# A fused two-layer transformer step: slack between engines and a longer routing schedule in the attention across heads

### What is the reference?

```python
def attn_b(x, Wq, bq, Wdown, bdown, Wup, bup, Wout, bout):   # H, Dh = 16, 8
    q = x @ Wq + bq
    kv = ((x @ Wdown + bdown) @ Wup + bup).reshape(B, T, H, 2 * Dh)
    k, v = jnp.split(kv, 2, axis=-1)
    q, k = apply_rope(q), apply_rope(k)      # same rotation on both
    att = softmax(einsum('bthd,btgd->bthg', q, k) / sqrt(Dh))
    return einsum('bthg,btgd->bthd', att, v).reshape(B, T, D) @ Wout + bout

def ffn(x, gate_w, gate_b, w1, b1, w2, b2):
    ...
    topk_val, topk_idx = lax.top_k(x @ gate_w + gate_b, 2)
    ...
    return out + x

x = x + attn_a(layernorm(x)); x = x + ffn(layernorm(x))
x = x + attn_b(layernorm(x)); x = x + ffn(layernorm(x))
```

### What was edited?

In a slot, ScalarE copies queries, keys and values of tile T+2 right after the exponentials, where it copied those of tile T+3 at the slot's end. The routing of a group is spread over ten slots, from the statistics to the last send, and each step stands at least a slot behind the step that it needs; the loop gets two more slots. The normalised rows are added to X by ScalarE (`keep_scaled`, four activations over 128x128 that recompute X*(scale+1)+shift), after GpSimd has formed scale+1 (`keep_more`), where GpSimd had one addition over 128x512. VectorE's routing steps stand at fixed places behind the tile's work.

```diff
--- before.py
+++ after.py
@@ -122,6 +122,7 @@
         MEG = sb("MEG", [P, GT, 2])
         RSG = sb("RSG", [P, GT])
         SHG = sb("SHG", [P, GT])
+        RSG1 = sb("RSG1", [P, GT])
         IOTA_E = sb("IOTA_E", [P, NE])
         IOTA_J = sb("IOTA_J", [ROW_TILES, 1])
         DEST = sb("DEST", [P, TILES, 2], I32)
@@ -182,6 +183,7 @@
         r_g2 = sem("r_g2")
         r_pow = sem("r_pow")
         r_rstd = sem("r_rstd")
+        r_more = sem("r_more")
         r_xg = sem("r_xg")
         r_xg2 = sem("r_xg2")
         r_xadd = sem("r_xadd")
@@ -458,6 +460,7 @@
                 a.then_inc(r_var, 1)
 
         def route_deviation(pool, n):
+            wait(pool, r_xg, n)
             deviation(pool, n, MEG, RSG[:, :], SHG[:, :], r_var, r_pow, r_rstd)
 
         def route_normalize(act, n, par, T0, t):
@@ -583,6 +586,19 @@
             if i == 3:
                 dve.tensor_copy(POS[:, par, :, :], POSF[:, :, :]).then_inc(r_pos, 1)
 
+        def keep_more(pool, n):
+
+            wait(pool, r_xadd, n)
+            pool.wait_ge(r_rstd, n + 1)
+            pool.tensor_scalar(RSG1[:, :], RSG[:, :], 1.0, None, ALU.add).then_inc(r_more, 1)
+
+        def keep_scaled(act, n, T0):
+
+            act.wait_ge(r_more, n - GROUPS + 1)
+            for t in range(GT):
+                a = act.activation(row_at(X, T0 + t), row_at(X, T0 + t), ACT.Identity, scale=RSG1[:, t:t + 1], bias=SHG[:, t:t + 1])
+            a.then_inc(r_xadd, 1)
+
         def route_keep(eng, n, par, T0):
 
             eng.tensor_tensor(tiles_at(X, T0, GT), tiles_at(X, T0, GT), XG[:, par, :, 0, 0:D], ALU.add).then_inc(r_xadd, 1)
@@ -858,7 +874,7 @@
 
         def over_eights(slot):
 
-            for T in range(-3, TILES + 2 * GT + 2):
+            for T in range(-3, TILES + 3 * GT):
                 slot(T, T % RING, T // GT)
 
         def attb_load(sp):
@@ -882,20 +898,22 @@
             def slot(T, s, g):
                 if exists(T + 1):
                     products(T + 1, (s + 1) % RING)
-                if s % GT == 1 and 2 <= g + 2 < GROUPS:
-                    combine(pool, 0, g + 2, s // GT)
-                if s % GT == 3 and 1 <= g + 2 < GROUPS:
-                    group_deviation(pool, GROUPS + g + 2, s // GT)
-                if s % GT == 2 and routed(g - 1):
+                if s % GT == 0:
+                    if 1 <= g + 1 < GROUPS:
+                        group_deviation(pool, GROUPS + g + 1, (g + 1) % 2)
+                    if routed(g - 2):
+                        route_numbers(pool, GROUPS + g - 2, g % 2, GT * (g - 2))
+                    if 2 <= g + 2 < GROUPS:
+                        combine(pool, 0, g + 2, g % 2)
+                if s % GT == 1 and routed(g - 3):
+                    route_settle(pool, GROUPS + g - 3)
+                if s % GT == 3 and routed(g - 1):
+                    wait(pool, r_xadd, GROUPS + g - 1)
                     route_deviation(pool, GROUPS + g - 1)
-                    route_numbers(pool, GROUPS + g - 1, 1 - s // GT, GT * (g - 1))
-                if s % GT == 2 and routed(g - 2):
-                    route_settle(pool, GROUPS + g - 2)
-                    route_keep(pool, GROUPS + g - 2, s // GT, GT * (g - 2))
-                if s % GT >= 2 and routed(g - 2):
-                    route_send(pool, GROUPS + g - 2, s // GT, [(s % GT - 2, k) for k in range(2)])
-                if s % GT < 2 and routed(g - 3):
-                    route_send(pool, GROUPS + g - 3, 1 - s // GT, [(s % GT + 2, k) for k in range(2)])
+                    keep_more(pool, GROUPS + g - 1)
+                if s % GT > 0 and routed(g - 3):
+                    rows = (((0, 0), (0, 1), (1, 0)), ((1, 1), (2, 0), (2, 1)), ((3, 0), (3, 1)))[s % GT - 1]
+                    route_send(pool, GROUPS + g - 3, (g - 3) % 2, rows)
 
             group_deviation(pool, GROUPS, 0)
             over_eights(slot)
@@ -938,16 +956,16 @@
                     mm.then_inc(b_sum, 1)
 
             def slot(T, s, g):
+                if s % GT == 0 and routed(g - 3):
+                    route_ranks(pe, GROUPS + g - 3)
                 if exists(T - 1):
                     total(T - 1, (s - 1) % RING, 0)
                 if exists(T + 3):
                     turn_in(T + 3, (s + 3) % RING)
                 if exists(T - 2):
                     turn_out(T - 2, (s - 2) % RING)
-                if s % GT == 3 and routed(g - 1):
-                    route_logits(pe, GROUPS + g - 1)
                 if s % GT == 1 and routed(g - 2):
-                    route_ranks(pe, GROUPS + g - 2)
+                    route_transpose(pe, GROUPS + g - 2, g % 2)
                 if exists(T - 2):
                     project_out(T - 2, (s - 2) % RING)
                 if exists(T + 3):
@@ -956,8 +974,8 @@
                     total(T - 1, (s - 1) % RING, 1)
                 if exists(T + 3):
                     keys(T + 3, (s + 3) % RING)
-                if s % GT == 2 and routed(g - 1):
-                    route_transpose(pe, GROUPS + g - 1, 1 - s // GT)
+                if s % GT == 1 and routed(g - 2):
+                    route_logits(pe, GROUPS + g - 2)
 
             over_eights(slot)
 
@@ -996,27 +1014,30 @@
                 a.then_inc(b_ex, 1)
 
             def slot(T, s, g):
+                if s % GT == 0 and routed(g - 3):
+                    route_exp(act, GROUPS + g - 3)
+                if s % GT == 2 and routed(g - 2):
+                    keep_scaled(act, GROUPS + g - 2, GT * (g - 2))
                 if exists(T):
                     exps(T, s)
+                if exists(T + 2):
+                    copies(T + 2, (s + 2) % RING)
                 if exists(T + 3):
                     turned_in(T + 3, (s + 3) % RING)
                 if exists(T - 2):
                     act.wait_ge(b_wvT, T - 1)
                     act.activation(BWVT[:, s % 2, :], psF[:, 0:P], ACT.Copy).then_inc(b_wvt, 1)
+                if s % GT == 1 and routed(g - 2):
+                    route_copy(act, GROUPS + g - 2)
                 if exists(T + 3):
                     latents(T + 3, (s + 3) % RING)
-                if s % GT == 2 and routed(g - 1):
-                    for t in range(GT):
-                        route_normalize(act, GROUPS + g - 1, 1 - s // GT, GT * (g - 1), t)
                 if exists(T + 4):
                     normalize(T + 4, (s + 4) % RING, g + 1)
-                if exists(T + 3):
-                    copies(T + 3, (s + 3) % RING)
-                if s % GT == 2 and routed(g - 1):
-                    route_copy(act, GROUPS + g - 1)
-                    route_second(act, GROUPS + g - 1, 1 - s // GT)
+                if s % GT == 0 and routed(g - 2):
+                    for t in range(GT):
+                        route_normalize(act, GROUPS + g - 2, g % 2, GT * (g - 2), t)
                 if s % GT == 1 and routed(g - 2):
-                    route_exp(act, GROUPS + g - 2)
+                    route_second(act, GROUPS + g - 2, g % 2)
 
             normalize(0, 0, 0)
             over_eights(slot)
@@ -1026,30 +1047,20 @@
                 return x[:, bass.ds(T, 1), :].rearrange("p a d -> p (a d)")
 
             def slot(T, s, g):
-                def route(i):
-
-                    if s % GT == 0 and routed(g - 2):
-                        route_top(dve, GROUPS + g - 2, i)
-                    if s % GT == 1 and routed(g - 2) and i < 4:
-                        route_top(dve, GROUPS + g - 2, 8 + i)
-                    if s % GT == 2 and routed(g - 2) and i < 4:
-                        route_rows(dve, GROUPS + g - 2, s // GT, i)
-
                 V = (s - 1) % RING
 
                 if exists(T):
                     dve.wait_ge(b_prod, 4 * (T + 1))
                     wait(dve, b_ex, T - 1)
                     dve.tensor_reduce(ATT[:, s % 2], PROD[:, s % 2], AX.X, ALU.add).then_inc(b_att, 1)
-                route(0)
-                route(1)
+                if s % GT == 2 and routed(g - 2):
+                    route_top(dve, GROUPS + g - 2, 0)
                 if exists(T):
                     dve.wait_ge(b_att, T + 1)
                     dve.tensor_reduce(AMX[:, s % 2, :], ATT[:, s % 2], AX.X, ALU.max, negate=True).then_inc(b_max, 1)
                 if exists(T - 3):
                     dve.wait_ge(b_o, T - 2)
                     dve.tensor_tensor(tile_at(X, T - 3), tile_at(X, T - 3), psF[:, 0:D], ALU.add).then_inc(b_x, 1)
-                route(2)
                 if exists(T - 1):
                     dve.wait_ge(b_ex, T)
                     dve.tensor_reduce(ASUM[:, :], EX[V % 2], AX.X, ALU.add).then_inc(b_red2, 1)
@@ -1060,6 +1071,8 @@
                     dve.wait_ge(b_red2, T)
                     wait(dve, b_wv, T - 2)
                     dve.reciprocal(ARS[:, V % 2, :], ASUM[:, :]).then_inc(b_rs, 1)
+                if s % GT == 2 and routed(g - 2):
+                    route_top(dve, GROUPS + g - 2, 1)
                 if exists(T - 2):
                     dve.wait_ge(b_sum, T - 1)
```

(26 more changed lines are left out.)

### What did one profiled run look like?

How to read it: one execution, slowest core, us unless ns; L and a number is a source line. 1 busy time by engine, 2 the same in 40 slices (tenths; PEclk the granted TensorE clock), 3 DMA queues, 4 the chain that set the end, 5 groups by cost and what they waited for, 6 DMA issues and landing times.

```text
span 1310.4 us, 29858 instructions
## 1 busy us (share of the span) xinstructions
PE 1040.9 (79%) x9560; PEld 818.7 (62%) x9561; DVE 740.3 (56%) x2063; ACT 687.6 (52%) x2079; POOL 763.4 (58%) x1120
## 2 busy tenths in 40 slices
PE   3798898988998719999957887877877852999991
PEld 1455555555555409999945676666666642999991
DVE  1577778778778423444434565575575751444444
ACT  1477686777777505555524544454444420555550
POOL 7754466766762454556547645866875752655551
PEclk9799999999999859999975877877777775999996
DMA  7200000000000056776730000000000007666666
GB/s 247 76 2 2 2 10 10 19 8 12 18 10 10 19 88 188 196 194 192 190 112 17 17 1 21 29 13 9 13 13 9 13 31 148 174 193 193 197 177 192
DMA packets 97455, 100.41 MB, mean 77 GB/s; under 512 B 13504, under 2 KB 67448, under 8 KB 97222
## 3 DMA queue, kind: packets, MB, share of 16 engines
q1 hardware_dynamic: 79942, 78.41, 22.0%
q0 software_dynamic: 9728, 16.95, 4.0%
q10 hardware_dynamic: 7680, 3.70, 1.4%
HBM read 76.72 MB, written 25.41 MB: 78 GB/s over the span
## 4 chain that ended last, share of the span: by engine, by line
PE 45%; POOL 18%; issue 13%; DVE 10%; ACT 9%; DMA 3%; POOLq 1%; SPq 0%; ACTq 0%; DVEq 0%
PE bank L936 10%; POOL rows_out L737 7%; PE bank L782 5%; ACT bank L995 5%; PE bank L793 5%; PE bank L1318 3%; PE bank L1279 3%; PE bank L1239 3%; POOL rows_in L600 2%; PE bank L918 2%; PE bank L1234 2%; DVE NMP L1474 2%; POOL SETTLE L736 1%; PE bank L1260 1%; DMA PT<-rows_out 1%
## 5 line engine op out<-in xcount | busy, mean ns | idle before, releaser
L758 ACT ACTIVATE QT<-bank,B 128x128 f32<-128x128 f32 x704 | 201.0, 368 | 203.4 <-PE bank L782 203.3
L737 POOL DMA_INDIRECT rows_out<-Y,XI x176 | 174.7, 992 | 90.9 <-POOL SETTLE L736 77.3
L1417 ACT ACTIVATE PT<-bank 128x512 f32<-128x512 f32 x320 | 187.8, 602 | 67.8 <-PE bank L1260 67.5
L782 PE MATMUL bank<-XIT,PT 128*128 128x128 f32 x1408 | 191.6, 281 | 6.8 <-issue 6.7
L793 PE MATMUL bank<-W,QT 128*128 x1408 | 187.1, 277 | 1.3 <-ACT QT L758 1.3
L782 PEld LDWEIGHTS bank<-XIT,PT 128*128 128x128 f32 x1408 | 175.0, 195 | 10.1 <-issue 9.4
L879 POOL TENSOR_TENSOR PT<-PT 128x512 f32<-128x512 f32 x128 | 157.1, 1259 | 30.4 <-ACT PT L979 30.0
L793 PEld LDWEIGHTS bank<-W,QT 128*128 128x128 f32 x1408 | 171.9, 193 | 1.6 <-issue 1.6
L600 POOL DMA_INDIRECT rows_in<-XG,POS x128 | 127.2, 994 | 35.1 <-issue 34.2
L1279 PE MATMUL bank<-KT,QT 48*128 48x384 bf16 (+3 forms) x512 | 123.0, 311 | 5.8 <-DVE NMP L1470 2.1
L1297 PE MATMUL bank<-QT,KT 50*128 50x384 bf16 (+3 forms) x512 | 123.1, 306 | 1.3 <-ACT PT L1417 1.2
(11 more groups left out here) (195 smaller groups left out, 2032.6 us busy)
## 6 DMA issues: line engine op xcount, KB each, us to landing
PT<-in_w_dram SPq DMA_DIRECT2D x176, 256.0 KB
XI<-rows_in SPq DMA_DIRECT2D x176, 65.0 KB
W<-in_w2pack_dram SPq DMA_DIRECT2D x4, 1536.0 KB, 13.3
PT<-rows_out SPq DMA_DIRECT2D x24, 256.0 KB, 3.6
rows_out<-Y,XI POOLq DMA_INDIRECT x176
X<-in_h_dram SPq DMA_DIRECT2D x8, 256.0 KB, 5.5
rows_in<-XG,POS POOLq DMA_INDIRECT x128, 2.4
PT<-rows_out ACTq DMA_DIRECT2D x8, 256.0 KB, 5.9
```

What stands on the lines that cost most here:

```text
L737: pool.indirect_dma_start(out=rows_out, out_offset=bass.IndirectOffsetOnAxis(ap=XI_I[:, u, D + 1:D + 2], axis=0), in_=Y[:, u % 4, :], in_o ...
L758: a = act.activation(HT[:, u % 2, c, :], psH[u % 2][:, c * P:(c + 1) * P], ACT.Gelu, bias=B1[:, bass.ds(e * FC + c, 1)])
L782: mm = pe.matmul(psH[u % 2][:, c * P:(c + 1) * P], W1[:, u, c * P:(c + 1) * P], XIT[:, u % 2, :], start=True, stop=True)
L1417: act.activation(PT[:, m % PT_SLOTS, :], psB[m % 2][:, :], ACT.Exp, scale=float(D) ** -0.5).then_inc(exp_done, 1)
```

### How long did it take before?

| what | value |
|---|---|
| time, median of 3 runs | 1312.61 us (1310.48 to 1315.95) |
| time of the profiled execution | 1312.16 us |
| span of its trace | 1310.4 us |
| busy over the span | PE 79%, PEld 62%, DVE 56%, ACT 52%, POOL 58% |
| mean granted TensorE clock | 0.872 |

### What did the forecast say?

The prediction took one loop through ScalarE and TensorE as the bound. From 1312.6 us it took 49 us for seven periods at 7 us and added 2 us for later routing: about 1265 us, between 1238 and 1292.

### Did it help?

New time over old: 0.952, so faster.

The changed kernel takes 1246.8 us (median of ten runs, 1239.85 to 1255.0), beside 1310.04 us for the kernel before on the same chips: a ratio of 0.952, interval 0.949 to 0.955, or 63 us less. The profiled execution took 1255.9 us, 9 us above that median, with a span of 1254.1 us.

What follows compares the result with a forecast made beforehand.

Steps and rivals of the forecast that it cites:

- The loop through ScalarE and TensorE: Where the change acts: exponentials, two copies, projections, second half of the sum, keys, then copies for the next exponentials; bounds the kernel.
- 10.4 us for a slot: Plain slot of the kernel before: its loop, with exponentials 3.12 us, second half-sum 3.59 us and keys 0.64 us, takes 10.4 us.
- the step from 42 to 48 us a period: Four slots take 48 us rather than 42, since VectorE waits for a routing exponential, 42.2 us in five times.
- moves each routing result a slot away from its use: In the routing, the change was said to put each result a slot away from its use; no size given separately.
- near 41 us: New period of four slots: TensorE, still waiting for ScalarE's copies of the turned tiles in each slot, holds it near 41 us.
- no period can be under about 36 us: Floor for four slots, claimed from the engines' busy times, with GpSimd losing about 1 us and ScalarE gaining about 2.
- The busy times that it named there: In 48 us: TensorE 37.2 at a granted clock of 0.78, GpSimd 34.9, VectorE 29.9, ScalarE 22.3; said to stay.
- seven periods at 7 us saved: Saving in the stage: seven periods of full flow at 7 us saved give 49 us.
- a rise of the clock would help: TensorE's clock: a rise would help the period, since the same sum runs at both speeds; no size given.
- 2 us of the gain for the longer schedule: End of the stage: the last groups' routing ends later, for which 2 us are taken off the gain.
- counter-case: Longer schedule only moves waits: low TensorE clock, period 48 us, some 8 us at the end, 1320 us; chance of slower 0.06.

### Why was the prediction right?

The prediction was faster, 1265 us within 1238 to 1292; measured were 1246.8 us, a ratio of 0.952.

**Main cause.** ScalarE copies the queries and keys of tile T+2 right after the exponentials, no longer those of T+3 at the slot's end behind TensorE's sum. This part alone in the kernel before took 1268.8 us, ratio 0.972 (0.967 to 0.977), and shortened tiles 0 to 31 from 351.2 to 308.1 us. It acts in two ways.

First, the exponentials now run beside the second half of TensorE's sum. In four periods with routing (tiles 12 to 28) they held 9.4 us a period of the chain that ended last before, and 3.0 us with the early copies alone; the period fell from 48.0 to 43.6 us while the granted clock only went from 0.79 to 0.81.

Second, in the slots ahead of the first routed group TensorE no longer sits idle for 2 us, after which its granted clock fell from 2.4 to 1.2 GHz and the same half of the sum took 3.78 instead of 2.05 us. The kernel before with only that idle time filled, by six useless matmuls a slot, took 1276.9 us, ratio 0.976 (0.971 to 0.981). Its first eight tiles took 75.8 us, beside 85.6 us before and 63.1 us with the early copies: the clock accounts for about 10 of the 22.5 us there. Once its clock stays up its slot takes 8.85 us, with the early copies 7.3 us; that 1.5 us is the overlap's own share. The Trainium skill says of this on the page "TensorE: Matmul & The Clock Gate", Part 1, that "the default state is throttled, and activity releases the throttle"; the run with useless matmuls agrees in the main, its slots granted 1.00 from 746 us on, after 0.88 and 0.74 in the two slots ahead, where those of before were granted 0.72 and 0.80.

**The loop through ScalarE and TensorE.** The prediction named it as the bound and took 10.4 us for a slot from its chain. This was right for the kernel as it ran, and with the copies put back to the slot's end and the rest of the change kept, the gain was gone (1322.5 us, ratio 1.011). The 10.4 us include time at the low clock, though: with the idle time filled the same loop took 8.85 us.

**The routing.** Here the mechanism was half wrong. The prediction put the step from 42 to 48 us a period down to VectorE's wait for a routing exponential, 8.4 us each time, and said that the change moves each routing result a slot away from its use. With the early copies alone, the routing left where it was, that wait shrank to 2.5 us each time: most of it went with the late copies and not with the routing's own place. And the logits are not so moved: TensorE forms them as the last thing of its slot, and VectorE takes them up near the head of its next one, ahead of the maxima that the exponentials need. With the spread routing alone the period stayed at 48.2 us and VectorE waited 11.2 us a period for the logits; it removed one wait and made another. On top of the early copies the spread did help: the period went from 43.6 to 40.3 us, and tiles 0 to 31 from 308.1 to 286.2 us. The two parts do not add: 0.972 and 1.011 alone, 0.952 together. Behind the early copies the wait for the logits is down to 5.5 us a period. With the two routing steps in question moved to the slot's end, the changed kernel fell to 1232.7 us and its period to 35.2 us, so this wait, with the low clock that went with it (granted 0.84 over these periods, 0.96 without it), held the period at 40.3 us, and not the amount of TensorE's work. The shares of the wait and of the clock were not parted.

**The period's number was luck.** The prediction put the new period near 41 us because TensorE still waits in each slot for ScalarE's copies of the turned tiles, and 40.3 us were measured; but what held it was VectorE's wait for the logits, which the prediction did not see. Its statement that no period can be under about 36 us was wrong: with the two routing steps late, three of four periods took 33.0 to 34.2 us. The busy times that it named there held TensorE's 37.2 us at a granted clock of 0.78; at 1.00 that work took 30.0 us.

**The sum.** The prediction counted seven periods at 7 us saved, 49 us. The period fell by 7.7 us. What the sum mis-sized most are the eight tiles before any group is routed: two periods at 7 us would be 14 us, and they brought 24.4 us (85.6 to 61.2 us), since nothing of the routing held them and the clock went from 0.7 or 0.8 to 1.00. The other tiles brought 40.6 us, where five periods at 7 us would be 35. The prediction had said that a rise of the clock would help, and put no number on it. The loop gained 65.0 us in all, 16 us more than forecast; that is why the kernel came out 18 us below the 1265 us.

**The tail.** The sum gave up 2 us of the gain for the longer schedule; the traces show 7.2 us (41.7 to 48.9 us from the last exponentials to the last send), about the 8 us that the prediction's own counter-case had. With the spread routing alone it is 49.1 us and with early copies alone 42.2 us, so it belongs to the schedule. Which of its steps costs this was not tried. Loop and tail together are 57.8 us of gain, near the 56.3 us by which the two traces' spans differ; the medians differ by 63 us, as the traced execution of the changed kernel lay 9 us above its median.

**The other side.** The strongest counter-case had the period stay at 48 us, TensorE at the low clock and the time at 1320 us. That is what the spread routing does alone: 48.2 us, a granted clock of 0.74 between 850 and 950 us (0.78 before), 1322.5 us. It did not come about because the early copies came with it.

**Rows kept by ScalarE.** Given back to GpSimd, the changed kernel took 1248.9 us, within the noise of 1246.8 us.

### What carries over to other kernels?

When an engine waits in the middle of a fixed order, look for a step that needs the far end of another engine's slot, and move the consumer by a whole slot; check every producer and consumer pair by its place inside the slot, not by the slot's number, since a result made last and used first has no slack. Where the granted clock in the windows lies between its two levels, count what the same instructions take at either level: a wait that is removed can be worth more than its own length. And spreading a chain over more slots is paid for at the end of the loop.

### What did the runs show of the hardware?

- Idle times of 1.97 and 1.98 us in TensorE, 21 us apart with one of 0.43 us between them, went with a granted clock of 0.72 and 0.80, as means of slots of 12 and 9 us. Filled so that at most 0.63 us were left, the clock fell once more (0.88 and 0.74 in two slots) and was then 1.00 for 39 us, and the kernel took 30 us less, the extra work included. With the early copies, 0.42 us were left and the clock was 1.00.
- Busy time at a lowered clock says little on what an engine can do: TensorE was busy 37.2 us in a period at 0.78, 35.0 us at 0.83, and 30.0 us, for the same work, at 1.00.
